# Late cross attention on eight cores: value products of two iterations in one block of 96 matmuls

## The diff under test

The value products of iterations 0 to 5 ran in six blocks, one in each of the iterations 2 to 7. Now they run in three blocks, in iterations 3, 5 and 7, each with the products of the iterations i - 3 and i - 2: 48 calls, 96 matmul records. The two halves lie side by side in the same bank, and ScalarE copies them out in one instruction of 128x224 in place of two of 128x112. The products of iterations 6 and 7 stay as they were; the numbers that the semaphores wait for follow the new counts. No arithmetic is changed.

```diff
--- before.py
+++ after.py
@@ -1057,20 +1057,23 @@
 
                 pe.wait_ge(m["exp"], STEP * i + 2 * n + 2)
                 bank = LAST_BANK if i == LAST else PV_BANK
+                half = i % 2 * 2 * S if i < LAST - 1 else 0
                 for h in range(2):
                     for t in range(4):
                         a, c = t // 2, 4 * n + 2 * h + t % 2
-                        mm = nc.tensor.matmul(PS[32 * t:32 * t + 32, bank, 0:2 * S], late_v[i // 4][:, c, 2 * (i % 4) + a, :],
+                        mm = nc.tensor.matmul(PS[32 * t:32 * t + 32, bank, half:half + 2 * S], late_v[i // 4][:, c, 2 * (i % 4) + a, :],
                                               late_p[i][:, c, a * 2 * S:(a + 1) * 2 * S],
                                               start=(n, h) == (0, 0), stop=(n, h) == (2, 1))
                 return mm
 
             def block(i):
 
-                if i == 2:
+                if i == 3:
                     pe.wait_ge(m["v_ones"], B)
                 else:
-                    pe.wait_ge(m["kept"], i - 2)
+                    pe.wait_ge(m["kept"], i // 2 - 1)
+                for n in range(3):
+                    product(i - 3, n)
                 for n in range(3):
                     mm = product(i - 2, n)
                 mm.then_inc(m["block"], 1)
@@ -1105,20 +1108,20 @@
                     scores(g - LAG)
                 if u == TURN and 1 <= i < STEPS:
                     turn_maxima(i - 1)
-                if u == TURN and 2 <= i < STEPS:
+                if u == TURN and i in (3, 5, 7):
                     block(i)
 
                 k = g - LAG
                 if k == LAST_TURN - 1:
                     pe.wait_ge(m["mx"], NKB * STEPS - 1)
-                    pe.wait_ge(m["kept"], 4)
+                    pe.wait_ge(m["kept"], 2)
                     pe.wait_ge(combine_set, 8)
                     gather(0, ALL_PV[0], own_values).then_inc(m["all_pv"], 1)
                 if k == LAST_TURN:
                     turn_maxima(LAST)
                     pe.wait_ge(m["mx"], NKB * STEPS)
                 if k == STEP * LAST - 1:
-                    pe.wait_ge(m["kept"], 6)
+                    pe.wait_ge(m["kept"], 3)
                     product(LAST - 1, 0)
                     product(LAST - 1, 1)
                 if k == STEP * LAST + 1:
@@ -1128,7 +1131,7 @@
             product(LAST, 1)
             gather(0, ALL_SUMS[0], own_sums).then_inc(m["all_sums"], 1)
             product(LAST, 2).then_inc(m["block"], 1)
-            pe.wait_ge(m["kept"], 8)
+            pe.wait_ge(m["kept"], 5)
             gather(1, ALL_SUMS[1], own_sums).then_inc(m["all_sums"], 1)
             gather(1, ALL_PV[1], own_values).then_inc(m["all_pv"], 1)
             pe.wait_ge(x_biased, 3)
@@ -1181,7 +1184,12 @@
 
             def keep(i):
 
-                act.wait_ge(m["block"], i - 1)
+                if i < STEPS:
+                    act.wait_ge(m["block"], i // 2)
+                    nc.scalar.activation(PA.x[0:128, after + (i - 3) * 2 * S:after + (i - 1) * 2 * S], PS[:, PV_BANK, 0:4 * S],
+                                         ACT.Copy).then_inc(m["kept"], 1)
+                    return
+                act.wait_ge(m["block"], i - 4)
                 bank = LAST_BANK if i == STEPS + 1 else PV_BANK
                 nc.scalar.activation(late_parts[i - 2], PS[:, bank, 0:2 * S], ACT.Copy).then_inc(m["kept"], 1)
 
@@ -1193,7 +1201,7 @@
                     act.wait_ge(m["klo"], NKB * B)
                 if i >= P_SLOTS and at == 0:
 
-                    act.wait_ge(m["block"], i - 2)
+                    act.wait_ge(m["block"], (i - 1) // 2)
                 x = PS[0:KC, RING[score_unit(k) % SLOTS_RING], :].rearrange("p (a q) -> p a q", a=2)[:, :, 0:QS]
                 p = late_p[i][:, 2 * at:2 * at + 2, :]
                 nc.scalar.activation(p, x, ACT.Exp, scale=HD ** -0.5).then_inc(m["exp"], 1)
```

## The computation

```python
def _L1_xattn_ref(q, k, v, W_q, b_q, W_k, b_k, W_v, b_v, W_o, b_o):
    qh = _split_heads(q @ W_q.T + b_q, bs)
    kh = _split_heads(k @ W_k.T + b_k, bs)
    vh = _split_heads(v @ W_v.T + b_v, bs)
    scores = jnp.einsum('bhqd,bhkd->bhqk', qh, kh) / jnp.sqrt(jnp.float32(D_K))
    weight = jax.nn.softmax(scores, axis=-1)
    attn = jnp.einsum('bhqk,bhkd->bhqd', weight, vh)
    concat = attn.transpose(0, 2, 1, 3).reshape(bs, -1, D_MODEL)
    return concat @ W_o.T + b_o
...
x = x + _L1_xattn_ref(_layernorm(x, axis=-1), ctx_1024, ctx_1024, ...)
```

## The kernel as it stood

| | before |
|---|---|
| time, median of 3 runs | 207.35 us (206.78 to 207.65) |
| the profiled execution: its own time | 207.13 us |
| its span on the page | 204.4 us (cores 204.2 to 204.8) |
| TensorE busy | 194.5 us, 95% |
| VectorE busy | 136.1 us, 67% |
| ScalarE busy | 126.7 us, 62% |
| share of the chain that ended last: TensorE, VectorE | 85%, 11% |
| granted TensorE clock | 1.0 on all cores |
| L1063 (value products) in the chain | 5% |
| L1022 (blocks for the maxima), L1051 (scores) in the chain | 6%, 5% |

### Profiler output for the unedited kernel

The page is one execution under the profiler, slowest core; times in us unless marked ns, Lnnn a source line. Parts: engine busy times, 40 slices in busy tenths (PEclk is TensorE's granted clock), DMA queues, the critical chain, the costliest instruction groups (busy, mean ns, idle before and its releaser), DMA issues.

```text
span 204.4 us, 4704 instructions; the slowest of 8 cores (204.2 to 204.8 us)
## 1 busy us (share of the span) xinstructions
PE 194.5 (95%) x1851; PEld 164.9 (81%) x1851; DVE 136.1 (67%) x359; ACT 126.7 (62%) x271; POOL 46.4 (23%) x54
## 2 busy tenths in 40 slices
PE   7889999899999999999998999999899999999995
PEld 7677877788899888889985674788788888778994
DVE  3663699876799687858735645667988888325322
ACT  5079677747375566564737749581377776775960
POOL 2029589991000000000020073102900000000000
DMA  5899963200599460200000039998995000000000
GB/s 81 254 284 248 235 248 126 107 1 3 158 346 343 29 37 4 56 5 3 0 11 0 3 75 216 227 220 176 280 311 229 3 3 0 3 3 5 0 0 13
DMA packets 5782, 22.22 MB, mean 109 GB/s; under 512 B 1830, under 2 KB 2438, under 8 KB 4480
## 3 DMA queue, kind: packets, MB, share of 16 engines
q1 hardware_dynamic: 5328, 21.72, 40.2%
q10 hardware_dynamic: 432, 0.20, 0.4%
HBM read 17.16 MB, written 0.06 MB: 84 GB/s over the span
## 4 chain that ended last, share of the span: by engine, by line
PE 85%; DVE 11%; issue 1%; ACT 1%; POOL 0%; ACTq 0%; POOLq 0%
PE PS L638 8%; PE PS L326 6%; PE PS L1022 6%; PE PS L661 5%; PE PS L1063 5%; PE PS L1051 5%; PE PS L663 5%; PE PS L662 5%; PE PS L617 4%; PE PS L618 4%; PE PS L619 4%; PE PS L1476 4%; PE PS L1467 4%; DVE ctxT L1230 3%; PE PS L943 2%; DVE plain L846 2%
## 5 line engine op out<-in xcount | busy, mean ns | idle before, releaser
L777 ACT ACTIVATE HL<-PS 125x512 fp32r<-125x512 f32 (+1 forms) x48 | 25.2, 541 | 26.3 <-PE PS L638 26.3
L862 DVE TENSOR_TENSOR HL<-PS,HL 125x512 fp32r<-125x512 f32 (+1 forms) x48 | 29.5, 622 | 9.0 <-ACT HL L777 7.5
L846 DVE CUSTOM_DVE_ANT_0 plain<-PS,plain,consts 128x500 f32<-128x500 f32 x42 | 30.2, 733 | 6.1 <-PE PS L619 5.9
L1230 DVE TENSOR_REDUCE ctxT<-PS 112x2 f32<-112x1000 f32 x24 | 27.9, 1194 | 4.9 <-PE PS L1022 4.9
L638 PEld LDWEIGHTS PS<-consts,plain 128*125 128x125 f32 x159 | 24.4, 186 | 2.5
L1199 ACT ACTIVATE plain<-PS 125x448 f32<-125x448 f32 x48 | 22.6, 547 | 5.3 <-PE PS L1051 5.0
L638 PE MATMUL PS<-consts,plain 128*125 128x128 f32 x159 | 25.1, 272 | 0.0
L788 ACT ACTIVATE plain<-plain,sums 128x1500 f32<-128x1500 f32 x14 | 21.6, 1546 | 4.3 <-DVE sums L854 4.2
L326 PE MATMUL PS<-ones 128*128 128x128 f32 x120 | 20.2, 302 | 1.1 <-POOL ones L1601 1.1
L661 PE MATMUL PS<-HL 125*128 125x512 f32 (+1 forms) x48 | 20.2, 422 | 0.7 <-DVE HL L862 0.6
L326 PEld LDWEIGHTS PS<-ones 128*128 128x128 f32 x120 | 18.2, 213 | 2.7 <-issue 1.1
(11 more groups left out here) (228 smaller groups left out, 361.2 us busy)
## 6 DMA issues: line engine op xcount, KB each, us to landing
weights_area<-in_experts SPq DMA_DIRECT2D x8, 1024.0 KB, 13.8
HL<-HL SPq DMA_DIRECT2D x20, 187.5 KB, 4.0
ctxT<-in_ctx_T SPq DMA_DIRECT2D x2, 750.0 KB, 18.5
plain<-in_bias SPq DMA_DIRECT2D x2, 750.0 KB, 19.2
weights_area<-in_ctx_V SPq DMA_DIRECT2D x2, 750.0 KB
weights_area<-in_fold SPq DMA_DIRECT2D x1, 1024.0 KB, 8.5
vo_w<-in_vo SPq DMA_DIRECT2D x1, 1024.0 KB, 27.8
HL<-plain SPq DMA_DIRECT2D x4, 187.5 KB, 4.1
```

Source lines behind the costliest of these rows:

```text
L777: nc.scalar.activation(pH[k % 3][:, 0:width(g)], PS[0:KC, 2 + k % 3, 0:width(g)], ACT.Copy)\
L846: nc.vector.tensor_tensor_reduce(prob[s][:, j * KB:(j + 1) * KB], PS[:, SCORE_BANKS[at % len(SCORE_BANKS)], 0:KB], bias_tile[s // GA][j], ...
L862: nc.vector.tensor_tensor(pL[k % 3][:, 0:width(g)], PS[0:KC, 2 + k % 3, 0:width(g)], pH[k % 3][:, 0:width(g)].bitcast(fp32), ALU.subtract) ...
L1230: nc.vector.tensor_reduce(late_part[i % 2].rearrange("p s w -> p (s w)")[:, at:at + 2], PS[0:2 * S, bank:bank + 2, 0:KB], AX, ALU.max).the ...
```

## Expected

TensorE paced the late attention with VectorE close behind; merging would make TensorE wait for VectorE's banks. A loss of 0.27 us up to the first block plus 2 x 0.53 gave 1.3 us: 208.6 us, range 207.3 to 209.6.

## Timing with the edit

Change in run time: +0.75%.

The kernel became slower: 208.85 us (median of 5 runs, 208.69 to 208.99) against 207.35 us, a ratio of 1.0075 with a 95% interval of 1.0051 to 1.0099, or 1.1 to 2.1 us. The profiled execution took 208.85 us; its cores' spans are 205.3 to 207.1 us, with a median of 205.6 against 204.5 before. Core 5, the slowest, was already 1.7 us behind core 4 when the late attention began (its first block for the maxima starts at 140.9, that of core 4 at 139.2), so the stages are compared on core 4, as in the rows of before. All cores were granted the upper of TensorE's two clock levels, 2.4 GHz, in both profiled runs (0.999 to 1.0 of it).

The account below looks back on a forecast made before the run.

Parts of the forecast that it names:

- the forecast mechanism: Late attention: VectorE runs dry in the long block, then TensorE waits for its banks; 0.27 + 2 x 0.53 = 1.3 us.
- The cycle of the merged kernel: Two late-attention iterations, from block to block through VectorE's reductions: 9.61 us against 9.08, so 0.53 lost in each of two cycles.
- The first block: Late attention, after iteration 2 without a block: it starts at 153.66 and ends at 156.12, 0.27 us later than 155.85.
- TensorE sets the pace of the kernel before: Late attention before the change: block follows block on TensorE, 9.08 us for two iterations, with VectorE close behind.
- its three spared copies: ScalarE's copies of value blocks: three go with the merge, off the path; no time was given for them.
- The way to the other side: Late attention: TensorE finds its banks free in time, only the edges count, three times 0.3 us saved; 206.4 us.

## Review

### Why the prediction was right

Some words first. An iteration of the late attention has a block of value products (the value block; 48 matmul records before, 96 in every second iteration of the changed or merged kernel), six matmuls whose results VectorE reduces to row maxima (maxima blocks, written to banks in pairs), the turn of these maxima on TensorE, a row in which ScalarE places them, and six exponentials of ScalarE over the scores. Each value block is copied out by ScalarE, and two iterations are timed from copy to copy.

The main cause: a value block in every iteration had filled the time in which TensorE would otherwise wait for VectorE and ScalarE. Put into every second iteration, it left the other one to those two engines: that iteration shortened by only 0.79 us (4.55 to 3.76), while the one with the double block grew by 1.22 (4.55 to 5.77). That is 0.43 us for each two iterations, twice, and 0.3 before the first block. Shortening the other engines' work together, by letting the reductions and the exponentials run over half of their columns in both kernels, brought the loss per two iterations from 0.43 to 0.18 us, and 0.50 us of waiting was still in the chain.

Two iterations, us, from copy to copy:

| | blocks of 48 | blocks of 96 | difference |
|---|---|---|---|
| as they are | 9.10 | 9.53 | +0.43 |
| half reductions | 8.87 | 9.31 | +0.44 |
| half exponentials | 9.10 | 9.53 | +0.43 |
| both halved | 8.65 | 8.83 | +0.18 |

Point by point:

- Forecast: 208.6 us, 1.3 us slower; measured 208.85, 1.5 us slower (1.1 to 2.1). The late attention itself shows 1.1 us of it (34.6 to 35.7 us on one core, and 1.1 in the median of the cores' spans). So the forecast mechanism came out 0.2 us smaller than its 1.3, and some 0.4 us, whose source stays open, came on top; that the sum lies so near to the device time is partly luck.
- The cycle of the merged kernel was added up as block, next maxima blocks, one reduction, the split, three reductions, the way to the next block: 9.61 us. Measured 9.53. The chain of waits goes through those pieces, and halving the exponentials left the 9.53 alone, so in the kernel as it is VectorE's chain sets this time, as forecast. In the trace the pieces are 0.67, 1.20, 0.43, 3.40, 1.39 and 2.44: three reductions back to back take 3.40 where 3.44 was added, the block 2.44 where 2.46 was, the split and the step ahead of it 0.01 less each. The way from the last reduction to the block is the 1.39 of before.
- The first block was forecast to end 0.27 us later. From the first maxima block to the copy of the block in iteration 3 core 4 took 16.2 us before (139.7 to 155.9) and 16.5 after (139.2 to 155.7).
- That TensorE sets the pace of the kernel before was only nearly so. With the reductions halved, the kernel before went from 4.55 to 4.43 us for an iteration, and with the exponentials halved too to 4.32, its chain then TensorE alone. So 0.23 us of each iteration were already the other engines' doing, inside matmuls that count as busy. The sum didn't need that step, as it started from the measured 9.08.
- ScalarE had no term: only its three spared copies were named, as off the path. That step failed. The copies are off the path, but the exponentials and the row are a second limit close behind the first: with the reductions halved the changed kernel still took 9.31 us against 8.87, because six exponentials (2.73 us), the placed row (0.34) and the scores that need it follow each other with nothing beside them. It didn't spoil the time only because VectorE's limit lies 0.2 us higher; halving the exponentials alone changed nothing (9.53).
- The Trainium skill (TensorE: Matmul & The Clock Gate, "Architectural detail: the array is 16× 32×32, not 1× 128×128") has ScalarE and VectorE take their queue strictly in order. The trace agrees: on core 4 of the changed kernel the turned maxima were through at 158.89, but the row started at 159.30, 0.03 us behind the last of the six exponentials (156.51 + 2.76).
- The way to the other side was that TensorE finds its banks free and only the edges count, three times 0.3 us saved, 206.4 us. The edges do shrink: 2 x 1.29 became 2.44, and the second 0.64 for the pair behind a block falls back to 0.45, together 0.33 us. But with both other engines' work halved, the merged kernel still took 0.18 more for two iterations: the wait for the row, 0.50 us, outweighs the edges. So free banks alone would not have given 206.4; the missing ScalarE term is what failed there.
- That the two halves of one bank and the one large copy are harmless was taken for granted. With the copy alone changed and blocks of 48 kept in place, the kernel took 207.62 us, a ratio of 1.0003.

Moving one pair of maxima blocks ahead of the value block, meant to feed VectorE during it, gained nothing in either kernel: 209.72 us with double blocks (208.85 without the move; 9.57 us for two iterations against 9.53) and 208.18 with single ones (207.35; 9.17 against 9.10). VectorE stood still for 1.80 us at the double block all the same, one step later.

What stays open: how the wait for the row would shrink if the row were placed ahead of the last exponentials, which wasn't tried, and the 0.4 us outside of the late attention.

### What to carry to other kernels

The three engines' loads were close here: of 4.55 us for an iteration TensorE needs 4.32 by itself, and VectorE was busy for 3.86 and ScalarE for 3.37. In such a pipeline a block of independent work in each iteration hides the others' latencies. Before work is bunched to save its edges, add up the iteration that loses the block: it shortens only to the next engine's time (here 3.8 us, not 4.55 less the 1.5 of block and edge), and the saved edges (0.33 us) have to beat that difference. Halving one engine's work tests only the first limit; here a second one stood 0.2 us behind it, and it took both halved together to see what the merge was worth.

### What the runs showed of the hardware that was not expected

- The maxima pair right behind a value block (32-row tiles, then full-height matmuls) takes 0.63 to 0.66 us, whatever the block's length (48 or 96 records); two such blocks elsewhere take about 0.45. The price is not the pair's: where the pair was moved ahead of the single block, the four score records behind it took 0.62 to 0.63 us in place of 0.43.
- A wait that is over can still cost time. In the kernel before, one maxima block of each iteration takes 0.44 us in the chain in place of 0.23, though the reduction that freed its bank had ended 0.1 us before it is counted to start (153.17 against 153.27). Its weight load began only then, at 153.23, while the load of the maxima block ahead, which waited for nothing, had begun before its matmul (152.54 against 152.65). With half reductions the same block takes 0.23; the turn, in exchange, takes 0.29 in place of 0.19, and the iteration 4.43 us in place of 4.55. Before, then with half reductions:

```profile
153.27 0.44 PE PS L1022
...
154.36 0.19 PE PS L1039 x2
```

```profile
155.32 0.23 PE PS L1022
...
156.21 0.29 PE PS L1039 x2
```

- In the kernel with single blocks and half reductions, TensorE stood still within one value block on five of eight cores, for 0.9 to 2.0 us, on all five behind the 29th record of the same block, with no engine to wait for (core 5):

```profile
156.91 0.89 PE PS L1063 x29
157.80 1.66 issue
159.46 0.77 PE PS L1063 x19
```

The queue that carries instructions (q8) gives a hint. On these five cores its next transfer began between 155.67 and 156.95 us, and TensorE went on 2.3 to 2.5 us behind that start (core 5: 156.95 and 159.46). On the three cores without the stall it began at 153.64 to 154.41. That fits matmuls whose instructions arrived late, but no run tested it, and why the transfer began late stays open. The stall moved that kernel's device time enough to hide the difference that the iterations show.
